# Two scan-and-FFN layers: the layers' passes in turn, the last batch in two token halves, experts with tokens on partitions, some products with C on GpSimd

### What is the reference?

```python
# state-space block of one layer; the context has 128 channels, 16 states for each of 256 channels
xc = conv(in_proj_w @ ctx); u = silu(xc + conv_b)
dt_lo, Bm, Cm = split(x_proj_w @ u)
delta = softplus(dt_proj_w @ dt_lo + dt_proj_b)
A = -exp(A_log)
def step(state, d, b, c, u):
    state = state * exp(d * A) + (d * u) * b
    return state, sum_n(state * c)
y = (scan(step) + D * u) * silu(layernorm(x))
x = x + y
# layer 0 FFN, 256 -> 1024 -> 256
x = x + (silu(n @ w_gate.T) * (n @ w_up.T)) @ w_down.T          # n = layernorm(x)
# layer 1 FFN, 8 experts of 176 hidden channels
top_p, top_i = top_k(n @ gate_w, 2); weights = scatter(softmax(top_p), top_i)
for e in range(8):
    y = y + weights[:, e:e+1] * ((silu(n @ w1[e]) * (n @ w3[e])) @ w2[e])
```

### Which lines change?

- Passes run in the order of ORDER: layer 0 of batches 0 and 1, layer 1 of batches 0 and 1, layer 0 of 2 and 3, layer 1 of 2, and then layer 1 of batch 3 as two passes of 128 tokens each (FIRST, SECOND). Both have 8 blocks, so there are 72 blocks; the end state of each FIRST block is kept in `carry` and put ahead of the SECOND block's tokens.
- All six weight matrices have tiles of their own; layer 1's are loaded during pass 1 from the queue that fills `spread`.
- For the experts the tokens are the stationary operand and 352 hidden channels (two experts) the moving one. The token weight is a per-partition scale. The hidden tile is then transposed (11 transposes per 128 tokens), and copied by ScalarE, before the down product; the bf16 weight matmul and the multiplication on its own are gone. The output is stored per 128 tokens.
- In the blocks of C_ON_POOL (21 of the first 56; the entries of FIRST and SECOND are not used) the scan writes into the ring and GpSimd multiplies by C in place.
- The mean's sign change moves to GpSimd. The schedule has 8 slots to a block, with a slot for every step in a table SLOT.

```diff
-NPASS = 2 * B
+NPASS = 2 * B + 1
+ORDER = ((0, 0), (0, 1), (1, 0), (1, 1), (0, 2), (0, 3), (1, 2), (1, 3), (1, 3))
+FIRST, SECOND = NPASS - 2, NPASS - 1
-HIDDEN_ON_POOL = ({1, 3}, {1, 3}, {1, 3}, {1, 3}, {0, 1, 2, 3, 4, 5}, {0, 1, 2, 3, 4, 5}, {0, 1, 2, 3, 4, 5}, set())
-WEIGH_ON_POOL = {4, 5, 6}
+HIDDEN_ON_POOL = ((0, 0, 1, 1), (0, 1, 1, 0), (1, 1, 1, 1, 1, 0, 0, 1), (1, 0, 1, 0, 0, 0, 0, 1), (1, 0, 1, 1),
...
+def c_on_pool(k):
+    return bool(C_ON_POOL[k // BP][k % BP]) and k // BP < FIRST
+def silu_on_act(p):
+    return p == NPASS - 1
+C_ON_POOL = ((1, 1, 0, 0, 0, 1, 0, 1),
+             (0, 0, 0, 0, 0, 0, 1, 0),
+             (1, 0, 1, 0, 0, 1, 0, 0),
+             (1, 0, 0, 0, 0, 0, 0, 1),
+             (0, 0, 1, 0, 1, 0, 1, 0),
+             (1, 0, 1, 0, 1, 0, 0, 0),
+             (1, 0, 1, 0, 1, 1, 1, 0),
...
-        wa, wb, wc = sb("wa", [P, KX * MOE]), sb("wb", [P, KX * MOE]), sb("wc", [P, MOE // P, DX])
+        wg, wu = sb("wg", [P, KX, HID]), sb("wu", [P, KX, HID])
+        w1, w3 = sb("w1", [P, KX, MOE]), sb("w3", [P, KX, MOE])
+        wd, w2 = sb("wd", [P, HID // P, DX]), sb("w2", [P, NK, DX])
...
+                if p == 1:
+                    sync.dma_start(w1[:], w1_t).then_inc(in_w[0], 16)
+                    sync.dma_start(w3[:], w3_t).then_inc(in_w[1], 16)
+                    sync.dma_start(w2[:], w2_t).then_inc(in_w[2], 16)
...
+                    i, c = divmod(j, NC)
                     for k in range(KX):
-                        last = nc.tensor.matmul(ps[:, a * L:(a + 1) * L], w[:, k, t * P:(t + 1) * P],
-                                                xnt[:, p % 2, k, :], start=(k == 0), stop=(k == KX - 1))
+                        last = nc.tensor.matmul(ps[:, 0:EC], tokens(p)[:, k, i * P:(i + 1) * P],
+                                                w[:, k, EC * c:EC * (c + 1)], start=(k == 0), stop=(k == KX - 1))
...
+            def turn_h(p, t, g):
...
+                for a, k in enumerate(range(TG * g, min(TG * (g + 1), NK))):
+                    last = nc.tensor.transpose(ps[:, a * P:(a + 1) * P], tokh[t][:, k * P:(k + 1) * P], idn)
+                done(last, ("turn_h", p, t, g))
...
+                    if k >= 2 and block_of(k - 2)[0] == FIRST:
+                        nc.scalar.activation(carry[:, (k - 2) % BP, :], states(hp[k % 2][:], FIRST, P)[:, :, P - 1], ACT.Copy)\
+                            .then_inc(carried, 1)
...
+                nc.vector.tensor_tensor_scan(by_b if c_on_pool(k) else tile, tile, by_b, 0.0, ALU.mult, ALU.add)\
+                    .then_inc(scanned, 1)
...
+            def times_c(k):
+                pool.wait_ge(scanned, k + 1)
+                p, n = block_of(k)[0], scan_len(block_of(k)[0])
+                tile = states(ring[:, k % NR], p, n)
+                nc.gpsimd.tensor_tensor(tile, tile, rows_bc(p, 1), ALU.mult)\
+                    .then_inc(c_by_pool, 1)
```

More of the change, by code:

```diff
@@ L23 @@
 EPS = 1e-5
-NPART = 3
+EC = 2 * EI
+NC = MOE // EC
+NK = MOE // P
+TG = 4
+NT = (NK + TG - 1) // TG
 PADW = DC - 1 + L
@@ L27, with moe, batch, nth @@
 ACT_FLOOR = -1e-15
-UNITS = [(0, 0, 1), (0, 1, 1), (0, 2, 2), (1, 0, 2), (1, 2, 2)]
+ORDER = ((0, 0), (0, 1), (1, 0), (1, 1), (0, 2), (0, 3), (1, 2), (1, 3), (1, 3))
+FIRST, SECOND = NPASS - 2, NPASS - 1
+UNITS = [(0, 0, 1), (0, 1, 1), (1, 0, 2), (0, 2, 2), (1, 2, 2)]
+GATES = ((0, 1), (4, 5), (2,), (3,), (6,), (FIRST,))
+def moe(p):
+    return ORDER[p][0] == 1
+def batch(p):
+    return ORDER[p][1]
+def nth(p):
+    return sum(moe(i) for i in range(p))
 def pass_of(i):
-    lay, b0, _ = UNITS[i]
-    return lay * B + b0
+    return ORDER.index(UNITS[i][:2])
@@ L37, in unit_of, with tiles, tiles_before, step_of @@
 def unit_of(p):
     return max(i for i in range(len(UNITS)) if pass_of(i) <= p)
-def tiles_of(p):
-    return HID // P if p < B else MOE // P
+def tiles(p):
+    return {FIRST: (0,), SECOND: (1,)}.get(p, (0, 1))
+def tiles_before(p):
+    return sum(len(tiles(i)) for i in range(p))
+def step_of(p):
+    return P if p in (FIRST, SECOND) else L
+def begin(p):
+    return P if p == SECOND else 0
+def gate_of(p):
+    p = min(p, FIRST)
+    return max(q for q in range(len(GATES)) if p in GATES[q])
@@ L80 @@
[L80 to L88, removed]
+HIDDEN_ON_POOL = ((0, 0, 1, 1),
+                  (0, 1, 1, 0),
+                  (1, 1, 1, 1, 1, 0, 0, 1),
+                  (1, 0, 1, 0, 0, 0, 0, 1),
+                  (1, 0, 1, 1),
+                  (0, 0, 1, 1),
+                  (1, 1, 0, 0, 0, 0, 0, 1),
+                  (0, 0, 1, 1),
+                  (0, 0, 1, 1))
@@ L95, with indices @@
     NPAR += n
+def indices(kind):
+    units, passes = range(len(UNITS)), range(NPASS)
+    if kind in ("make_a", "constants"):
+        return [(0,)]
+    if kind in ("conv", "conv_silu", "conv_u"):
+        return [(i, h) for i in units for h in range(HV) if kind != "conv_u" or i in BY_TANH]
+    if kind in ("project_x", "keep_x", "project_dt", "dt_abs", "dt_exp", "dt_more", "dt_ln", "lost", "log", "delta", "delta_u"):
+        return [(i,) for i in units]
+    if kind in ("gate_stats", "gate_aggr", "gate_power", "gate_silu"):
+        return [(q,) for q in range(len(GATES))]
+    if kind in ("times_b", "c_pool"):
+        return [(k,) for k in range(NBLK)]
+    if kind in ("sum_half", "gate_y"):
+        return [(p, h) for p in passes for h in range(HV)]
+    if kind in ("route", "top2", "route_exp", "route_w"):
+        return [(p,) for p in passes if moe(p)]
+    if kind in ("gate", "tanh", "silu", "up", "keep_up", "hidden"):
+        return [(p, j) for p in passes for j in range(groups_of(p))]
+    if kind in ("turn_h", "keep_h"):
+        return [(p, t, g) for p in passes if moe(p) for t in tiles(p) for g in range(NT)]
+    if kind == "down":
+        return [(p, t) for p in passes for t in tiles(p)]
+    if kind == "add_down":
+        return [at for p in passes for at in ([(p, t) for t in tiles(p)] if moe(p) else [(p,)])]
+    return [(p,) for p in passes]
@@ L98, in schedule, with used @@
+def used(kind, *at):
+    if kind == "keep_up":
+        return hidden_on_pool(*at)
+    if kind == "silu":
+        return not silu_on_act(at[0])
+    if kind == "c_pool":
+        return c_on_pool(at[0])
+    return True
 def schedule():
     at = {}
[L101 to L142, removed]
@@ L143, in schedule @@
+    for kind, slots in SLOT.items():
+        for index, slot in zip(indices(kind), slots, strict=True):
+            if used(kind, *index):
+                at.setdefault(slot, []).append((kind, *index))
     return at
@@ L149, with reader_of @@
 READER = {"conv": "conv_silu", "project_x": "keep_x", "project_dt": "dt_more", "turn_y": "add_y", "turn_x": "keep_xt",
-          "route": "top2", "turn_w": "keep_w", "gate": "silu", "up": "hidden", "weight": "weigh", "down": "add_down"}
+          "route": "top2", "gate": "silu", "up": "hidden", "turn_h": "keep_h", "down": "add_down"}
+def reader_of(kind, p, *at):
+    if kind == "conv" and p in BY_TANH:
+        return "conv_u", p, *at
+    if kind == "gate" and silu_on_act(p):
+        return "tanh", p, *at
+    if kind == "up" and hidden_on_pool(p, *at):
+        return "keep_up", p, *at
+    return READER[kind], p, *at
 def bank_uses():
@@ L156, in bank_uses @@
     for slot in SLOTS:
-        if slot == EARLY:
+        if slot == TICK * EARLY:
             early, ready = list(count), ready[:3]
-        if slot == 2 * NBLK + 1:
-            ready += [2 * NBLK - 1] * 4
+        if slot == TICK * (2 * NBLK + 1):
+            ready += [TICK * (2 * NBLK - 1)] * 4
         for kind, p, *at in AT.get(slot, []):
-            if kind not in READER or (kind == "down" and at[0]):
+            if kind not in READER or (kind == "down" and not moe(p) and at[0]):
                 continue
[L164 to L168, removed]
+            if kind == "down" and not moe(p):
+                at = []
+            for use in [(kind, p, h) for h in range(HV)] if kind == "project_dt" else [(kind, p, *at)]:
                 b = ready.index(min(ready))
@@ L171, in bank_uses @@
                 count[b] += 1
[L172 to L178, removed]
+                ready[b] = slot_of[reader_of(kind, p, *at)] + TICK / 2
     return uses, early
@@ L314, in pool_groups @@
         def pool_groups(p, j):
[L315 to L319, removed]
+            return sum(sum(HIDDEN_ON_POOL[i]) for i in range(p)) + sum(HIDDEN_ON_POOL[p][:j + 1])
         def wait_hidden(eng, p, j):
@@ L343, in hidden_cols, with rows_of, tokens, states @@
         def hidden_cols(p, j):
-            return hid[:, p % 2, group(p, j)[0]:group(p, j)[-1] + 1, :]
-        def wide(tile, p, j):
-            return tile[:, 0:len(group(p, j)), :]
-        def narrow(ps, p, j):
-            return ps[:, 0:L * len(group(p, j))].rearrange("p (a n) -> p a n", n=L)
+            if not moe(p):
+                return hid[:, p % 2, 2 * j:2 * j + 2, :].rearrange("p a n -> p (a n)")
+            i, c = divmod(j, NC)
```

(161 more changed lines are left out.)

481 lines of the change are left out of this document (248 added, 233 removed), and 8 rows, old and new, of tables (C_ON_POOL, SLOT).

### What did one profiled run look like?

The page is one execution under the profiler, slowest core; times in us unless marked ns, Lnnn a source line. Parts: engine busy times, 40 slices in busy tenths (PEclk is TensorE's granted clock), DMA queues, the critical chain, the costliest instruction groups (busy, mean ns, idle before and its releaser), DMA issues.

```text
span 402.4 us, 5329 instructions
## 1 busy us (share of the span) xinstructions
PE 331.7 (82%) x1724; PEld 236.2 (59%) x1724; DVE 316.1 (79%) x426; ACT 233.6 (58%) x466; POOL 246.1 (61%) x157
## 2 busy tenths in 40 slices
PE   2881896298599759967977887997999799999996
PEld 1631342176487338746735655665766577688775
DVE  2258999799998985999993999899898969524540
ACT  2577979946387577654799354767376435330200
POOL 0109957699594649784958874899289933640000
PEclk9996699579799878998996998999999999999999
DMA  7299556208424250471445764341350000000000
GB/s 254 85 202 301 188 137 145 71 14 193 112 52 104 61 104 0 97 175 43 106 111 119 275 195 109 66 89 31 75 134 1 0 28 0 2 0 28 1 0 28
DMA packets 30592, 37.55 MB, mean 93 GB/s; under 512 B 2980, under 2 KB 28516, under 8 KB 29796
## 3 DMA queue, kind: packets, MB, share of 16 engines
q1 hardware_dynamic: 29844, 32.62, 32.6%
q10 hardware_dynamic: 720, 4.59, 3.3%
HBM read 19.11 MB, written 1.31 MB: 51 GB/s over the span
## 4 chain that ended last, share of the span: by engine, by line
PE 39%; DVE 24%; issue 12%; ACT 11%; POOL 8%; DMA 3%; SPq 2%; ACTq 0%; DVEq 0%; POOLq 0%
DVE hp L806 13%; PE gen L556 11%; PE gen L578 10%; PE gen L469 6%; PE hp L556 4%; POOL ring L1005 3%; DVE ring L812 3%; ACT hp L686 2%; PE hp L578 2%; PE yps L505 2%; POOL hid L1014 2%; POOL hid L1021 2%; DVE th L870 2%; DMA spread<-val 2%; SPq L425 2%
## 5 line engine op out<-in xcount | busy, mean ns | idle before, releaser
L1005 POOL TENSOR_TENSOR ring<-spread,bcrep 128x1024 f32<-128x1024 f32 x64 | 149.7, 2358 | 26.5 <-DMA spread<-val 24.1
L806 DVE TENSOR_TENSOR_SCAN hp<-hp,ring 128x1024 f32<-128x1024 f32 x64 | 146.6, 2291 | 9.3 <-ACT hp L686 5.5
L686 ACT ACTIVATE hp<-spread,par 128x256 f32<-128x256 f32 x256 | 109.1, 466 | 42.5 <-DVE ring L812 39.9
L812 DVE TENSOR_TENSOR ring<-hp,bcrep 128x1024 f32<-128x1024 f32 x64 | 78.0, 1218 | 1.1
L556 PE MATMUL gen<-xnt,wa 128*128 128x256 f32 x284 | 72.9, 401 | 4.0 <-DVE th L870 3.3
L578 PE MATMUL gen<-wc,hid 128*128 128x256 f32 x260 | 66.0, 413 | 6.1 <-ACT pos L670 4.0
L556 PE MATMUL gen<-xnt,wb 128*128 128x256 f32 x256 | 65.1, 398 | 5.6 <-ACT pos L670 5.6
L556 PEld LDWEIGHTS gen<-xnt,wa 128*128 128x128 f32 x284 | 54.5, 198 | 16.5 <-DVE th L870 5.6
L578 PEld LDWEIGHTS gen<-wc,hid 128*128 128x128 f32 x260 | 53.3, 210 | 15.4 <-ACT pos L670 4.3
L1014 POOL TENSOR_TENSOR hid<-th,upc 128x512 f32<-128x512 f32 (+1 forms) x26 | 31.4, 1207 | 50.1 <-ACT upc L735 44.8
L556 PEld LDWEIGHTS gen<-xnt,wb 128*128 128x128 f32 x256 | 48.6, 197 | 18.4 <-ACT pos L670 6.4
(11 more groups left out here) (122 smaller groups left out, 343.4 us busy)
## 6 DMA issues: line engine op xcount, KB each, us to landing
spread<-val SPq DMA_DIRECT2D x128, 128.0 KB, 2.4
bcrep<-bc_rows SPq DMA_DIRECT2D x32, 256.0 KB, 6.3
wa<-w_t ACTq DMA_DIRECT2D x1, 1408.0 KB, 7.1
wb<-w_t ACTq DMA_DIRECT2D x1, 1408.0 KB, 7.4
wc<-w_t ACTq DMA_DIRECT2D x1, 1408.0 KB, 7.0
xs<-x SPq DMA_DIRECT2D x2, 512.0 KB, 7.6
wa<-w_gate_t SPq DMA_DIRECT2D x1, 1024.0 KB, 5.2
wb<-w_up_t SPq DMA_DIRECT2D x1, 1024.0 KB, 7.0
```

What stands on the lines that cost most here:

```text
L686: ins = nc.scalar.activation(hp[k % 2][:, m, :], spread[:, g, 0, h, :], ACT.Exp, scale=aneg[:, a:a + 1])
L806: nc.vector.tensor_tensor_scan(tile, tile, ring[:, k % NR].rearrange("p m l -> p (m l)"), 0.0, ALU.mult, ALU.add).then_inc(scanned, 1)
L812: nc.vector.tensor_tensor(ring[:, k % NR], hp[k % 2][:], bcrep[:, p % 2, 1], ALU.mult)\
L1005: nc.gpsimd.tensor_tensor(ring[:, k % NR], spread[:, g, 1, h, :].unsqueeze(1).to_broadcast([P, NM, L]), bcrep[:, p % 2, 0], ALU.mult).then ...
```

### How fast was the old version?

| | before |
|---|---|
| time, median of 3 (lowest to highest) | 404.02 us (403.46 to 404.15) |
| the profiled execution: time, span | 404.25 us, 402.4 us |
| TensorE matmul busy | 331.7 us, 82% |
| VectorE busy | 316.1 us, 79% |
| GpSimd busy | 246.1 us, 61% |
| ScalarE busy | 233.6 us, 58% |
| granted TensorE clock, mean | 0.923 of full speed |
| matmuls gate and up from wa and wb, down from wc (gen banks) | 72.9 + 65.1, 66.0 us |

### What was expected?

VectorE, with TensorE close behind, was taken to bound the part up to the last scan, TensorE alone the tail. 404 - 20 - 23 = 361 us, plus 11 us given back, makes 372 us, range 355 to 394.

### Did it help?

New time over old: 0.9289, so faster.

The changed kernel takes 374.66 us (median of 4, 373.71 to 376.46) against 403.79 us of the kernel before on the same chip: a ratio of 0.9289, 95% interval 0.9263 to 0.9314, or 29 us less. The profiled execution has a span of 373.3 us, before 402.4 us.

What follows compares the result with a forecast made beforehand.

Steps and rivals of the forecast that it cites:

- TensorE alone sets the tail, and the tail shrinks from 66 to 43 us: After the last scan: TensorE, busy 34.5 of 35 us, alone sets the end; the remaining 66 us become 43 us.
- 33 us of TensorE's work: After the last scan: about one batch of experts remains, gate and up matmuls, transposes and down, together 33 us.
- 10 us of serial work: After the last scan: norm, routing and store add 10 us to the expert work.
- the difference, 23 us: From tail to scan part: some 23 us of work pulled forward must fit into TensorE's gaps, about 6 us in each 35.
- Taking 21 products (26 us) off VectorE gives 20 us net: Scan part: 21 products with C, 26 us, and small weight casts leave VectorE; some splitting returns, 20 us net.
- 11 us more are given back: Scan part: TensorE, VectorE and GpSimd all nearly full, so 11 us are added back to the 361 us sum.
- GpSimd ends near 275 us of busy time: GpSimd, whole kernel: from 246 us busy, takes 50 us of products, loses about 21 us of weighting, ends near 275 us.
- TensorE's total hardly changes: TensorE, whole kernel: total work hardly changes, since transposes, 2.4 us a batch, replace the weight matmuls.
- A transpose was put at 0.11 us: After the last scan: 22 transposes at 0.11 us each, counted within the 33 us of expert work.
- The matmul of 352 columns was put at 0.64 us by scaling: After the last scan: 32 gate and up matmuls at some 0.64 us, scaled from 8 instructions in 1.92 us.
- The strongest way to be slower: Scan part: scans stall behind GpSimd's in-order queue, its added 50 us all lengthening it; about 410 us, slower at 0.11.

### Why was the prediction right, and where it was off?

**What caused the gain.** TensorE has the most work, and after the change it stands still less and runs at a higher clock. Its idle time fell from 70.7 to 50.2 us (20.5 us) and its busy time from 331.7 to 323.1 us (8.6 us), together the 29.1 us of the span. Work was pulled out of the tail to fill the gaps: after the last product with C, that is in the tail, the kernel before still had 28.0 us of gate and up products and 19.7 us of down products (two batches of them), the changed kernel 18.2 and 9.8 us (one batch).

That a higher clock shortens the busy time is seen where TensorE's work is the same: it was busy 323.1 us at a mean granted clock of 0.959, 327.9 us at 0.948 with all products with C on VectorE, and 329.7 us at 0.918 with other slots. Busy time times clock is 306 us before and 310 us after, so the work did not shrink much. But for the three runs with equal work it is 310, 311 and 303 us, so this measure tells nothing closer than 8 us, and that all of the 8.6 us are clock is likely but not shown. In the kernel before, the clock was 1.00 from 330 to 365 us, where TensorE was busy 34.5 of 35 us, and 0.80 from 50 to 85 us, where it was busy 24.2 of 35 us (length; busy us of PE, PEld, DVE, ACT and POOL with instructions; clock, DMA share, GB/s):

```profile
50.00:85.00 35.00, 24.17 (x117) 12.23 (x116) 31.79 (x30) 29.44 (x57) 24.65 (x15) 0.80 0.43 103
```

1.00 stands for 2.4 GHz, and values below it for a mix with 1.2 GHz. Over all profiled variants, TensorE's idle time and the span go together, with one out of line: 50.2 us in the changed kernel (span 373.3 us), 63.7 with all products with C on VectorE (391.6), 67.0 with other slots (396.7), 67.9 with the last batch whole (407.2), 70.7 in the kernel before (402.4), 72.0 layer by layer (409.9), 80.7 in the kernel before with products on GpSimd (421.0) and 82.6 in that kernel with GpSimd relieved (421.7). VectorE and GpSimd seem to act on the time through this, since they decide how soon the sums, and with them the FFNs, can be given to TensorE.

**What each part carries.** The gain hangs on the order in which the engines issue the work. The changed kernel with nothing changed but the slots of its table, which set the order of issue, took 398.5 us, so some 23 of the 29 us are lost though every step is the same. With the table kept and all 21 products with C put back on VectorE it took 391.3 us, so with this table, which was fitted to them, they carry 16.7 us, all of it before the last scan. The other 13 us belong to the new order of passes, the two halves, the experts' new layout and the table together; no run separates them. With the passes layer by layer the kernel took 410.6 us against 398.5 us in the new order, but with one table for each, and tables for the same work differ by more than these 12.2 us.

The parts are not terms that add up. The products with C, put alone into the kernel before, made it 21 us slower (425.2 us), and still 17 us slower (421.2 us) when GpSimd was freed of the expert weighting and was busy 273.6 us, less than in the changed kernel. So GpSimd's total is not the cause. The waits speak for the product's place in GpSimd's order: TensorE's sums waited for it 15.1 us in the first of these two runs and 16.6 us in the second, in three waits each, and in the first VectorE stood idle 5.9 us behind one of them. That a better place in the old order would have paid was not tried.

**The steps of the prediction.**

- *TensorE alone sets the tail, and the tail shrinks from 66 to 43 us.* The mechanism was right: TensorE is busy 53.2 of the last 56.7 us before and 32.5 of 37.2 after. The sizes were off at the start. The scan at 333.68 us in the chain was read as the last one; the chain holds only the scans that others waited for, and two more followed. In the timeline of before (start, length, engine, line, what):

```profile
333.68 2.29 DVE L806 TENSOR_TENSOR_SCAN hp<-hp,ring 128x1024 f32<-128x1024 f32 x1
...
337.92 2.29 DVE L806 TENSOR_TENSOR_SCAN hp<-hp,ring 128x1024 f32<-128x1024 f32 x1
...
342.19 2.29 DVE L806 TENSOR_TENSOR_SCAN hp<-hp,ring 128x1024 f32<-128x1024 f32 x1
344.52 1.23 DVE L812 TENSOR_TENSOR ring<-hp,bcrep 128x1024 f32<-128x1024 f32 x1
```

  The tail was 56.7 us before and is 37.2 us after. For after, the prediction counted 33 us of TensorE's work, which is right (32.5 us), and 10 us of serial work, where TensorE is idle only 4.7 us. Both tails were taken too long, by 9 and by 6 us, so the difference, 23 us, came out near the measured 19.5 us. That is luck: with the tail of before read right and the rest of the sum kept, it would have given 381 us.
- *Taking 21 products (26 us) off VectorE gives 20 us net, 6 us being lost to more splitting; 11 us more are given back, because all three engines are nearly full.* That makes 9 us for the part with the scans, and 9.6 us were measured. The two terms inside are both too large. The products' move alone made the last product come 18.2 us sooner, in place of 26. Without it that part is 8.6 us longer than before (354.3 against 345.7 us), in place of 17; about 2 us of each come from that variant's profiled execution being a long one. That the 8.6 us are the pulled-forward expert work and the eight extra short blocks is argued; GpSimd, busy 224 of 354 us there, was not full.
- *GpSimd ends near 275 us of busy time.* Right: 276.5 us, 49.4 us of them for the products with C.
- *TensorE's total hardly changes.* Its busy time fell by 8.6 us, at a higher clock; its work is the same within what can be told. A transpose was put at 0.11 us and takes that where several follow one another (4 in 0.44 us in the chain of before); the 22 in the tail were busy 3.4 us. The matmul of 352 columns was put at 0.64 us by scaling and took 0.59 us in the tail (8 instructions, four matmuls, in 2.38 us).
- *The strongest way to be slower, scans stalled behind GpSimd's in-order queue, 410 us.* It did not come in the changed kernel, where VectorE's scans wait 5 us in all for GpSimd. A kin of it came when the products were put alone into the kernel before, at 425 us: there it was TensorE's sums that waited. It was a matter of the order that each engine is given, which the prediction took for granted: it costed the work and not the table of slots, on which some 23 us hang.

The forecast of 372 us is 3 us from the measured 374.7 us, inside the range of 355 to 394 us. The mechanism in it was right: work leaves VectorE and the tail, and goes into TensorE's gaps. That it came so close is in part luck, since errors of 6 to 9 us cancelled within each half of the sum.

**Left open.** What the order of the passes is worth, since one table for each order was tried. What the two halves of the last batch gain: the variant with that batch whole scattered from 396.9 to 410.3 us and had slots of its own. And which slots matter in the kernel's own table.

### What carries over to other kernels?

When the engine with the largest total also has gaps, look for work that can fill them before looking for work to remove: here about the same matmul work took 29 us less, since less of it was left for after the last scan. Measure the move of work to a slower engine together with the order of issue: the same 21 products were worth 16.7 us in one kernel and cost 21 us in another. Where the order is a fitted table, a variant with a table of its own tells little by one run; first find out how far two tables for the same work lie apart, here 23 us. Find where a stage ends from the timeline of its instructions and not from the chain, which leaves out those that nobody waited for.

### What did the runs show of the hardware?

Some small VectorE instructions do not end before GpSimd's running instruction does. The instruction that adds epsilon to two variances took 0.16 us in the kernel before, where another of that kind stood in front of it and took 0.54 us on average, and took 0.90 us on average in the changed kernel, where it comes first. (These are the instances of 2 elements a partition.) In the timeline of after:

```profile
181.04 2.36 POOL L1185 TENSOR_TENSOR ring<-ring,bcrep 128x1024 f32<-128x1024 f32 x1 [0.48 <-DVE ring L974]
...
182.58 0.84 DVE L1010 TENSOR_SCALAR ve<-mv 128x2 f32<-128x2 f32 x1
...
190.12 2.39 POOL L1172 TENSOR_TENSOR ring<-spread,bcrep 128x1024 f32<-128x1024 f32 x1
190.24 2.29 DVE L1083 TENSOR_TENSOR d<-top 128x2 f32<-128x2 f32 x1
```

The first ends at 183.42 us, GpSimd's product at 183.40; the second at 192.53 us and GpSimd's at 192.51. Both VectorE instructions work on two elements a partition. Of the first kind, ten of the eleven instances in this kernel began while GpSimd was at work, and each ended 0.02 to 0.03 us after GpSimd's instruction; three of these were products with C. Being small is not what matters: the aggregation of the statistics just before (L1008) took 0.17 us on average, GpSimd busy or not. The Trainium skill, "SBUF — State Buffer", section "SBUF: two separate sides", says that VectorE and GpSimd have a port pair in common that one of them locks for a whole instruction, and that VectorE needs it in a 2-port mode or, against a GpSimd instruction that reads SBUF, with two SBUF inputs. These rows agree; one other instance of the second kind, at 151.78 us, took 0.16 us with GpSimd's power instruction running beside it, and does not. The scans and the products with C from PSUM are not stretched (2.29 and 1.22 us in both kernels with GpSimd busy beside them). The stretch falls on the chain from the norm to the router. With all products with C on VectorE the same instruction took 0.35 us on average, and two of its eleven instances were held. So it is a price of the products with C on GpSimd that no row of GpSimd shows: by an estimate from these means, 11 x (0.90 - 0.35) = 6 us of VectorE's time for this one instruction. Whether it lengthened the kernel was not measured.
